# Finer waits at the seams of a feed-forward stage, and a broadcast moved behind the first chunk of the next chain

### Which function is being tuned?

```python
kv = x @ W.T;  K, V = kv[..., :d], kv[..., d:]
attn = softmax(einsum('bqd,bkd->bqk', x, K) + mask)          # causal
x = layernorm(x + (x + einsum('bqk,bkd->bqd', attn, V)))
x_prev = shift(x, 1)                                         # previous position
xr = mu_r * x + (1 - mu_r) * x_prev
xk = mu_k * x + (1 - mu_k) * x_prev
r = sigmoid(xr @ W_r.T)
k_act = square(relu(xk @ W_k.T))
x = layernorm(x + r * (k_act @ W_v.T))
```

### What does the change do?

Four places in the feed-forward stage. The square of relu(k) and its split are done in two halves of four channel chunks each, in place of one piece. The square for the second layer norm's second sum is also done in halves, and the ones-matmuls of both sums wait for each evacuated chunk or half, in place of the whole tile. The two broadcast matmuls `l2bc` are emitted, for the first three tiles, after chunk 0 of the next tile's r chain, in place of before that chain.

```diff
@@ emit_chain, after each chunk
                 evac_fn(dck)
+                if pe_drip and dck == 0:
+                    pe_drip.pop(0)()
                 for _ in range(3):
                     if drip:
                         drip.pop(0)()
@@ between the k and the v chain
-        W("scalar", M[("ev", "k", NCH - 1, tt)])
-        M[("kaf", tt)] = I("scalar", lambda sc: sc.activation(
-            out=T3[5][:, :, :], in_=T3[2][:, :, :], func=AF.Square), "act")
-        W("vector", M[("kaf", tt)])
-        W("vector", M[("mm", "r", NCH - 1, tt)])
-        guard("vector", lambda v: v.tensor_copy(TB3[3][:, :, 0:512], T3[5][:, :, :]), "dve")
-        M[("ka", tt)] = guard("vector", lambda v: v.scalar_tensor_tensor(
-            TB3[3][:, :, 512:1024], TB3[3][:, :, 0:512], -1.0, T3[5][:, :, :],
-            op0=ALU.mult, op1=ALU.add), "dve")
+        for hf in range(2):
+            c0, c1 = hf * 4, hf * 4 + 4
+            W("scalar", M[("ev", "k", c1 - 1, tt)])
+            mkf = I("scalar", lambda sc, c0=c0, c1=c1: sc.activation(
+                out=T3[5][:, c0:c1, :], in_=T3[2][:, c0:c1, :], func=AF.Square), "act")
+            W("vector", mkf)
+            if hf == 0:
+                W("vector", M[("mm", "r", NCH - 1, tt)])
+            guard("vector", lambda v, c0=c0, c1=c1: v.tensor_copy(
+                TB3[3][:, c0:c1, 0:512], T3[5][:, c0:c1, :]), "dve")
+            m = guard("vector", lambda v, c0=c0, c1=c1: v.scalar_tensor_tensor(
+                TB3[3][:, c0:c1, 512:1024], TB3[3][:, c0:c1, 0:512], -1.0,
+                T3[5][:, c0:c1, :], op0=ALU.mult, op1=ALU.add), "dve")
+        M[("ka", tt)] = m
@@ after the v chain
-        W("scalar", M[("x2p", tt)])
-        M[("sq2", tt)] = I("scalar", lambda sc: sc.activation(
-            out=T3[1][:, :, :], in_=T3[0][:, :, :], func=AF.Square), "act")
-
-        W("tensor", M[("x2p", tt)])
+        for hf in range(2):
+            c0, c1 = hf * 4, hf * 4 + 4
+            W("scalar", M[("ev", "v", c1 - 1, tt)])
+            M[("sq2", tt, hf)] = I("scalar", lambda sc, c0=c0, c1=c1: sc.activation(
+                out=T3[1][:, c0:c1, :], in_=T3[0][:, c0:c1, :], func=AF.Square), "act")
+
         if tt > 0:
             W("tensor", M[("y", tt - 1)])
         for cc in range(NCH):
             last = cc == NCH - 1
+            W("tensor", M[("ev", "v", cc, tt)])
...
-        W("tensor", M[("sq2", tt)])
         for cc in range(NCH):
             last = cc == NCH - 1
+            W("tensor", M[("sq2", tt, cc // 4)])
...
-        W("tensor", M[("l2b", tt)])
-        O("tensor", lambda t: t.matmul(psV.ap()[:, 512:1024], ONESR.ap(), A2R.ap()[0:1, :],
-                                       start=True, stop=True))
-        M[("l2bc", tt)] = I("tensor", lambda t: t.matmul(
-            psT.ap(), ONESR.ap(), B2R.ap()[0:1, :], start=True, stop=True), "pe")
+        def emit_l2bc(tt=tt):
+            W("tensor", M[("l2b", tt)])
+            O("tensor", lambda t: t.matmul(psV.ap()[:, 512:1024], ONESR.ap(),
+                                           A2R.ap()[0:1, :], start=True, stop=True))
+            M[("l2bc", tt)] = I("tensor", lambda t: t.matmul(
+                psT.ap(), ONESR.ap(), B2R.ap()[0:1, :], start=True, stop=True), "pe")
+
+        if tt + 1 < NTT:
+            pe_drip.append(emit_l2bc)
+        else:
+            emit_l2bc()
```

More of the change, by code:

```diff
@@ L688, in build_program @@
     drip = []
+    pe_drip = []
     for tt in range(NTT):
```

### What does the profiler show before the change?

How to read it: one execution, slowest core, us unless ns; L and a number is a source line. 1 busy time by engine, 2 the same in 40 slices (tenths; PEclk the granted TensorE clock), 3 DMA queues, 4 the chain that set the end, 5 groups by cost and what they waited for, 6 DMA issues and landing times.

```text
span 1854.1 us, 17712 instructions; the slowest of 8 cores (1846.6 to 1854.1 us)
## 1 busy us (share of the span) xinstructions
PE 1466.1 (79%) x7000; PEld 711.2 (38%) x7000; DVE 776.6 (42%) x1137; ACT 256.0 (14%) x295; POOL 33.2 (2%) x36
## 2 busy tenths in 40 slices
PE   0999888896787888889976422979897889779894
PEld 0444477782333443444432101433343234324340
DVE  4333222224443333333342397235644662466243
ACT  3100000000000000000001101222232123222311
POOL 0221000000000000000000000000000000000000
PEclk9999999997898998999988755989898989889997
DMA  6222100000000000000000001323142214213411
GB/s 199 91 85 66 43 24 23 24 1 1 1 1 1 1 1 1 1 1 1 1 1 0 0 1 45 104 78 91 34 145 71 68 57 148 68 46 106 122 46 45
DMA packets 127890, 85.36 MB, mean 46 GB/s; under 512 B 2624, under 2 KB 117440, under 8 KB 127808
## 3 DMA queue, kind: packets, MB, share of 16 engines
q1 hardware_dynamic: 121216, 67.45, 12.6%
q0 software_dynamic: 2432, 8.39, 1.4%
q10 hardware_dynamic: 4160, 8.39, 1.2%
HBM read 71.64 MB, written 12.58 MB: 45 GB/s over the span
## 4 chain that ended last, share of the span: by engine, by line
PE 75%; DVE 15%; ACT 4%; DMA 3%; issue 2%; DVEq 0%; SPq 0%; ACTq 0%
PE psAB L735 28%; PE psV L433 11%; PE psAB L351 11%; PE psAB L313 10%; PE psAB L269 9%; PE psT L549 2%; DMA X0F<-x 2%; ACT PS L384 1%; DMA WQ<-wvp 1%; DVE T L657 1%; DVE T L653 1%; DVE TB L779 1%; DVE TB L666 1%; DVE T L607 1%; DVE X1F L614 1%
## 5 line engine op out<-in xcount | busy, mean ns | idle before, releaser
L735 PE MATMUL psAB<-TB,WFQB 128*128 128x512 bf16 x2304 | 516.8, 388 | 106.4 <-DVE WFQB L712 53.4
L735 PEld LDWEIGHTS psAB<-TB,WFQB 128*128 128x128 bf16 x2304 | 228.0, 100 | 399.4 <-issue 141.9
L712 DVE SCALAR_TENSOR_TENSOR WFQB<-WFQB,WFQE 128x1024 bf16<-128x1024 bf16 x96 | 117.3, 1223 | 234.5 <-ACT WFQB L708 234.3
L433 PE MATMUL psV<-VH,PT 128*128 128x512 bf16 x544 | 178.6, 427 | 25.7 <-DVE PT L418 25.7
L313 PE MATMUL psAB<-WQ,X0H 128*128 128x256 bf16 x1024 | 176.3, 281 | 25.0 <-DMA WQ<-wvp 25.0
L269 PE MATMUL psAB<-X0H,WQ 128*128 128x512 bf16 x512 | 153.9, 382 | 45.8 <-DVE WQ L247 45.8
L313 PE MATMUL psAB<-WQ,X0L 128*128 128x256 bf16 x512 | 143.4, 280 | 0.0
L708 ACT CAST WFQB<-WFQE 128x1024 bf16<-128x1024 f32 x96 | 100.0, 1042 | 294.6 <-PE psAB L735 224.9
L384 ACT ACTIVATE PS<-psAB,NEGM 128x512 f32<-128x512 f32 x40 | 27.1, 686 | 716.2 <-DVE NEGM L375 716.2
L351 PE MATMUL psAB<-KH,X0H 128*128 128x512 bf16 x320 | 122.0, 381 | 0.0
L351 PE MATMUL psAB<-KL,X0H 128*128 128x512 bf16 x320 | 122.0, 381 | 0.0
(11 more groups left out here) (134 smaller groups left out, 1199.5 us busy)
## 6 DMA issues: line engine op xcount, KB each, us to landing
WFQE<-wtr SPq DMA_DIRECT2D x32, 512.0 KB, 4.2
WFQE<-wtk SPq DMA_DIRECT2D x32, 512.0 KB, 4.3
WFQE<-wtv SPq DMA_DIRECT2D x32, 512.0 KB, 4.5
X0F<-x SPq DMA_DIRECT2D x4, 2048.0 KB, 12.5
y<-X1F ACTq DMA_DIRECT2D x4, 2048.0 KB, 8.2
WQE<-wat SPq DMA_DIRECT2D x8, 512.0 KB, 4.0
FSW<-wat POOLq DMA_DIRECT2D x8, 512.0 KB, 4.0
WQ<-wvp SPq DMA_DIRECT2D x8, 512.0 KB, 4.8
```

The costliest lines, as they stand in the source:

```text
L433: first=first, last=last, n6=n6: t.matmul(psV.ap()[:, dh * 512:(dh + 1) * 512], ptsb[:, pofs:pofs + 128], vw[:, kc, dh * 512:(dh + 1) * 51 ...
L712: "vector", lambda v, s=s, h=h: v.scalar_tensor_tensor(WFQB4[:, :, s, 128:256], WFQB4[:, :, s, 0:128], -1.0, WFQE3[h][:, :, :], op0=ALU.mu ...
L735: t.matmul(psAB.ap()[:, bank * 512:(bank + 1) * 512], WFQB4[:, cc, s, wrow * 128:(wrow + 1) * 128], TB3[rhs_tb][:, cc, xofs: xofs + 512], ...
```

### What were the times without the change?

| quantity | value |
|---|---|
| median of three runs | 1856.43 us (1856.06 to 1861.33) |
| profiled execution | 1855.62 us, span 1854.1 us |
| spans of the eight cores | 1846.6 to 1854.1 us |
| mean granted TensorE clock | 0.894 to 0.898 |
| PE busy | 1466.1 us, 79% |
| DVE busy | 776.6 us, 42% |
| ACT busy | 256.0 us, 14% |
| chain that ended last | PE 75%, DVE 15%, ACT 4%, DMA 3% |

### Did it help?

Faster: a run takes 1.6% less time than it did.

| quantity | before | after |
|---|---|---|
| median of eight runs each | 1856.29 us | 1826.27 us (1823.37 to 1832.59) |
| ratio, 95% interval | | 0.9836 [0.9818, 0.9855] |
| profiled execution | 1855.62 us, span 1854.1 us | 1827.69 us, span 1826.1 us |
| median span of each die's cores | 1852.0 and 1850.8 us | 1818.1 and 1819.2 us |

The kernel became 30.0 us faster, where 28 were forecast.

A forecast was written before the change was run, and what follows sets the result against it. In the last 700 us, TensorE's weight chains alternate with seams where it waits for VectorE and ScalarE. Gains of 21 + 6.4 + 1.5, about 29 us off 1856.4, 28 taken, give 1828 us, between 1819 and 1837.

The forecast's parts named there:

- r begins 10.1 us earlier in each of three seams: Seam v to r: with the broadcast behind chunk 0, r begins at about 1308.1 us in place of 1318.18.
- The broadcast's 3.75 us come back inside the r chain: The moved broadcast still interrupts the r chain for 3.75 us or less, leaving net 6 to 8 us a seam.
- A wait of up to 0.7 us behind chunk 0: In the r chain, chunk 0 (5.6 us or more) covers the statistics, done at 1314.4, up to about 0.7 us.
- The k-to-v seams gain 1.6 us each: Four seams: VectorE starts 1.8 us earlier after half a square, less 0.2 us for two more instructions; 6.4 us in all.
- nothing moves into the k chain: Both halves of the square still stand behind the last ReLU in ScalarE's order, so the k chain hides none of them.
- The end gains 1.5 us: At the last sums, seven eighths of the first sum run while TensorE would wait for the last evacuation: 1.5 us.
- Finer waits in the inner seams are hidden behind xr: In the three earlier v-to-r seams, the earlier start of the sums gains nothing, being hidden behind xr.
- The terms add up: Whole kernel: 21 us (v to r), 6.4 (k to v) and 1.5 (end) sum to about 29 us, of which 28 taken.
- The other side, denser chains at a lower clock: Denser chains granted 5% less clock over some 650 us cost 32 us, kernel about 1861 us; slower given 0.02.

### Why was the prediction right?

The kernel takes 1826.3 us; 1828 were forecast. The main cause of the 30 us is the place of the broadcast in TensorE's order. Before, the r chain of the next tile stood behind the second layer norm's statistics, although it needs nothing from them. With the broadcast behind chunk 0 as the only change, the feed-forward stage (first r matmul to the start of the last broadcast) was 25.2 us shorter on the mean of the eight cores, of the 31.2 us of the full change; with it put back ahead of r and all else kept, 26.8 us were lost again. A seam below is a stretch between two weight chains; the inner seams are the three from a tile's v chain to the next tile's r chain, and a chain's chunk is 24 matmuls.

- **r begins 10.1 us earlier in each of three seams: right.** From the last v matmul to the first of r, core 0 shows 31.1 us before and 21.0 after, 30.4 us in three seams. What remains is VectorE's preparation of xr, the operand of r.
- **The broadcast's 3.75 us come back inside the r chain: the mis-sized term.** It takes 1.91 us there. Core 0, windows of the trace (stretch, length, busy time and count of PE, PEld, DVE, ACT and POOL, mean granted TensorE clock, DMA share, GB/s); before, the broadcast and chunk 0 of r behind it:

```profile
1311.40:1315.20 3.80, 3.71 (x5) 1.20 (x6) 1.93 (x3) 0.00 (x0) 0.00 (x0) 0.50 0.00 0
1315.20:1322.40 7.20, 7.20 (x26) 2.92 (x26) 0.00 (x0) 0.00 (x0) 0.00 (x0) 0.73 0.00 0
```

  and after, the wait for xr, chunk 0 and the broadcast:

```profile
1294.80:1301.60 6.80, 0.00 (x0) 0.00 (x0) 6.61 (x2) 0.00 (x0) 0.00 (x0) 0.83 0.00 0
1301.60:1309.20 7.60, 7.53 (x25) 2.87 (x25) 4.36 (x7) 2.54 (x3) 0.00 (x0) 0.70 0.01 3
1309.20:1311.10 1.90, 1.90 (x5) 0.65 (x6) 0.76 (x2) 1.82 (x3) 0.00 (x0) 1.00 0.00 0
```

  Before, the broadcast came after 7.8 us of idling and ran at a granted clock of 0.50, that is 1.2 GHz; behind chunk 0 it runs at 1.00, 2.4 GHz. That is 1.84 us a seam. The net was forecast at 6 to 8 us a seam, 21 in three; the 10.1 us by which r begins earlier, less 1.91, are 8.2 a seam, 24.7 in three. The Trainium skill, page "TensorE: Matmul & The Clock Gate", section "What's actually happening", says that half rate is the default and that activity releases it; the rows of 0.50 and 1.00 agree.
- **A wait of up to 0.7 us behind chunk 0, taken at 5.6 us: not there.** TensorE now idles 7 us for xr, the clock falls, and chunk 0 takes 7.5 us at 0.70, about what it took before (7.2 us at 0.73) and long enough to cover the statistics. With whole sums, which keep TensorE busy until 1.4 us before r begins, chunk 0 took 5.3 us at 1.00 and the broadcast waited 1.1 us.
- **The k-to-v seams gain 1.6 us each: 1.3 in fact.** The wait fell from 50.3 to 45.1 us in four seams. VectorE starts 1.8 us earlier, as forecast, but in two pieces it needs 7.4 us for its part in place of 6.8, and only 0.2 us more were allowed for. With the square in one piece again and all else kept, the stage was 5.9 us longer on core 0. The step that nothing moves into the k chain was right: ScalarE starts both halves after the last ReLU.
- **The end gains 1.5 us: 1.7.** TensorE's gap before the last sums is gone.
- **Finer waits in the inner seams are hidden behind xr: right for the seam, open for the clock.** With whole sums and all else kept, an inner seam took the same 21.0 us from v to r. But the stage was 5.8 us longer on the mean of the eight cores, where the end explains 1.7: the r and k chains of the four tiles took 354.9 us in place of 351.4, and in the first inner seam of core 0 12 matmuls behind the broadcast ran at a granted clock of 0.50. With the broadcast moved as the only change, so with sums and square whole, no such stretch followed that seam on any core.
- **The terms add up: right for the whole, not part by part.** Beside the moved broadcast, the halved square and the finer sums together took 6.0 us off the stage, where 7.9 were forecast for the k-to-v seams and the end. Either of them alone left it as long as it was (659.7 and 660.2 us on the mean of the eight cores, against 659.9 with the broadcast moved alone), since the chains behind the seams became longer. Why the clock of these chains depends on both was not found.
- **The other side, denser chains at a lower clock: did not come.** The stage's mean granted clock rose from 0.92 to 0.95 on core 0.

Summed on core 0: 30.4 - 3 × 1.91 + 4 × 1.3 + 1.7 = 31.6 us, and 32.0 were measured for the stage. That the forecast came within 2 us is in part luck: the inner seams gave 3.7 us more than forecast, the k-to-v seams 1.2 less, and the slowest core gained less than the others. Between the slowest cores of the two profiled executions the stage became 28.9 us shorter: on core 7 it is 656.5 us, against 653.1 on core 0. Its chain that ended last (start us, us, what) holds two weight loads of the k chain:

```profile
1349.82 4.95 DMA WFQE<-wtk
1354.84 10.46 DMA WFQE<-wtk
1365.38 1.05 ACT WFQB L709
1366.52 1.24 DVE WFQB L713
```

The second, 10.46 us for a load whose median is 4.0, runs beside the store of y issued at 1353.90, and TensorE waits 2.4 us for the split. Core 5 of the kernel before shows such a load of 9.0 us and waits only 0.6 us in all. That the store delays the load was not tried.

### What carries over to other kernels?

In an in-order queue, look for work that the next operation does not need but stands ahead of: here 10 us a seam went to the statistics and a broadcast that only the normalisation used, and moving two matmuls won 25 of the stage's 31 us. Place the moved work behind a piece long enough to cover what it waits for, and price it at the clock it will find there. Finer waits shorten a wait where they start the engine that ends it (half a square, the last sums); where another operand ends it, they only move the idle time. A shorter wait is not yet a shorter stage: here the halved square cut 1.3 us from each of four waits, and with whole sums the stage kept its length, because the r and k chains took 4.8 us more.

### What did the runs show of the hardware?

The granted clock can fall to 0.50 (1.2 GHz) in the middle of a dense stretch: in the changed kernel with its sums whole again, 12 matmuls behind the first moved broadcast took 4.8 us, although TensorE had idled only 1.1 us since a chunk at 1.00 (2.4 GHz). All eight cores showed the drop there. With the broadcast moved as the only change the same steps, equal to within 0.4 us, stayed at 1.00 on all eight (24 matmuls in 4.8 us on core 0). The Trainium skill, page "TensorE: Matmul & The Clock Gate", section "Why this matters for your kernels", puts mid-kernel drops down to idle gaps; the 7 us wait for xr agrees, while this drop had no long gap just ahead of it. Between cores of one execution, too, the stage differed by up to 7 us (657.1 to 664.2 with the broadcast moved alone), so a change of a few microseconds in such a stage is read from several cores.
